# Causal attention on one core: masked score maxima taken for four heads at a time

**Profile.** How to read it: one execution, slowest core, us unless ns; L and a number is a source line. 1 busy time by engine, 2 the same in 40 slices (tenths; PEclk the granted TensorE clock), 3 DMA queues, 4 the chain that set the end, 5 groups by cost and what they waited for, 6 DMA issues and landing times. The chain is left out here.

```text
span 2138.7 us, 40039 instructions
## 1 busy us (share of the span) xinstructions
PE 1752.9 (82%) x10124; PEld 1026.5 (48%) x10125; DVE 1385.2 (65%) x3928; ACT 1037.2 (48%) x2062; POOL 510.3 (24%) x668
## 2 busy tenths in 40 slices
PE   5774599999969957888889889878739699999987
PEld 3442244444445534555445445447715355555544
DVE  4554577777625547778778778764444388888845
ACT  0222266666644537788778788763412122222221
POOL 0001211122213321210220220205427411221156
PEclk8986699999989978999999999999859899999999
DMA  4999554555436644332432432328712111111165
GB/s 130 204 216 197 99 97 91 92 96 99 68 102 205 213 152 76 76 91 59 88 77 56 91 88 53 79 57 261 252 61 66 55 57 56 54 54 58 42 208 156
DMA packets 427895, 231.72 MB, mean 108 GB/s; under 512 B 286820, under 2 KB 401900, under 8 KB 427756
## 3 DMA queue, kind: packets, MB, share of 16 engines
q1 hardware_dynamic: 406452, 162.23, 32.3%
q0 software_dynamic: 21376, 68.70, 11.0%
HBM read 150.69 MB, written 79.76 MB: 108 GB/s over the span
## 5 line engine op out<-in xcount | busy, mean ns | idle before, releaser
L723 ACT ACTIVATE xa_prob<-xa_neg,xa_nmax 128x512 f32<-128x512 f32 x512 | 356.9, 722 | 124.0 <-DVE xa_nmax L676 123.0
L676 DVE CUSTOM_DVE_ANT_0 xa_neg<-xa_sc,xa_bias 128x512 f32<-128x512 f32 x512 | 342.8, 687 | 89.1 <-PE xa_sc L623 74.2
L633 PE MATMUL xa_ptp<-k_ident,xa_prob 128*128 128x128 f32 x2048 | 321.3, 281 | 0.9 <-ACT xa_prob L723 0.6
L623 PE MATMUL xa_sc<-xa_ks,xa_qs 96*128 96x512 bf16 x512 | 204.1, 399 | 100.3 <-DVE xa_nmax L676 52.6
L984 DVE CUSTOM_DVE_ANT_0 sa_neg<-sa_sc,kf_causal 128x128 f32<-128x128 f32 (+3 forms) x512 | 232.6, 488 | 70.1 <-PE sa_sc L918 63.1
L633 PEld LDWEIGHTS xa_ptp<-k_ident,xa_prob 128*128 128x128 f32 x2048 | 249.3, 145 | 49.0 <-issue 5.7
L1018 ACT ACTIVATE sa_pT<-sa_st 128x512 f32<-128x512 f32 (+3 forms) x512 | 204.7, 439 | 131.6 <-PE sa_st L946 92.3
L1998 PE MATMUL ex_hp<-xk_w,ex_xgT 128*128 x576 | 261.3, 597 | 0.0
L709 ACT COPY xa_pT<-xa_ptp 128x512 f32<-128x512 f32 x320 | 183.2, 573 | 0.0
L918 PE MATMUL sa_sc<-sa_ks,sa_qs 96*128 96x128 bf16 (+3 forms) x512 | 154.4, 314 | 19.4 <-DMA sa_ks<-scratch_parts 17.9
L623 PEld LDWEIGHTS xa_sc<-xa_ks,xa_qs 96*128 96x128 bf16 x512 | 50.0, 98 | 238.2 <-DVE xa_nmax L676 152.1
(11 more groups left out here) (240 smaller groups left out, 2922.8 us busy)
## 6 DMA issues: line engine op xcount, KB each, us to landing
scratch_qkv<-ps_qkv SPq DMA_DIRECT2D x32, 384.0 KB, 3.4
scratch_parts<-ps_parts POOLq DMA_DIRECT2D x32, 384.0 KB, 3.4
scratch_parts<-pc_parts POOLq DMA_DIRECT2D x32, 384.0 KB, 2.6
scratch_ys<-ex_ysb SPq DMA_DIRECT2D x72, 128.0 KB, 1.7
ps_src<-scratch_qkv SPq DMA_DIRECT2D x128, 64.0 KB, 3.4
xa_mask<-in_mask_Bx1xSxS_ik_dram SPq DMA_DIRECT2D x8, 1024.0 KB, 9.3
rt_raw<-in_L_ffn_w_dram SPq DMA_DIRECT2D x16, 512.0 KB
sa_qs<-scratch_parts SPq DMA_DIRECT2D x32, 192.0 KB, 2.9
```

The lines of the kernel that those rows point to most:

```text
L623: nc.tensor.matmul(sc[:, j % NSC], qs[:, q % 2, h, t * P:(t + 1) * P], ks[:, q % 2, h], start=True, stop=True).then_inc(sc_done, 1)
L633: last = nc.tensor.transpose(ptp[:, i % NPT, kt * P:(kt + 1) * P], prob[:, i % NP_, kt * P:(kt + 1) * P], k["ident"][:])
L676: nc.vector.tensor_tensor_reduce(out=neg[:, j % NA], in0=sc[:, j % NSC], in1=bias[:, t], scale=-1.0, scalar=HUGE, op0=ALU.add, op1=ALU.min ...
L723: nc.scalar.activation(prob[:, j % NP_], neg[:, j % NA], ACT.Exp, bias=nmax[:, j % NM:j % NM + 1], scale=-1.0).then_inc(prob_done, 1)
```

**Old kernel.**

| | before |
|---|---|
| time, median of 3 | 2132.13 us |
| the profiled execution: its own time | 2140.33 us |
| its span | 2138.7 us |
| TensorE busy (matmul) | 1752.9 us (82%) |
| VectorE busy | 1385.2 us (65%) |
| ScalarE busy | 1037.2 us (48%) |
| GpSimd busy | 510.3 us (24%) |
| mean granted TensorE clock | 0.923 |

**Computes.**

```python
def _L0_attn_ref(inputs, W_qkv, b_qkv, W_out, b_out):
    x = inputs @ W_qkv + b_qkv
    x = x.reshape(Bv, HEADS, Sv, -1)
    q, k, v = jnp.split(x, 3, axis=-1)
    scale = (2 * HIDDEN) ** (-0.5)
    qk = jnp.einsum('bhse,bhte->bhst', q, k) * scale
    mask = jnp.triu(jnp.full((Sv, Sv), -jnp.inf, dtype=qk.dtype), k=1)
    attn = jax.nn.softmax(qk + mask, axis=-1)
    sa = jnp.einsum('bhst,bhte->bhse', attn, v).reshape(Bv, Sv, -1)
    return sa @ W_out + b_out
```

**Change tried.** The units' score matmuls are regrouped: at every fourth unit TensorE computes one query tile's scores of all four heads, one bank for each head. On the diagonal tile it first multiplies the triangular mask `later` with the identity and then adds the scores; the tiles before it are a matmul of their own. One `tensor_reduce` of VectorE takes the maxima of the four heads at once, and the next burst waits until it is done. The constants in `ks` become -1, as the maximum isn't negated any more. The float32 table `causal` and the buffer `neg` go. The first score matmul now waits for `later`.

```diff
-    k["causal"] = keep.sb("causal", [P, TT, S])
...
-                nc.gpsimd.memset(k["causal"][:], 0.0).then_inc(causal_0, 1)
...
-                pool.wait_ge(causal_0, 1)
-                nc.gpsimd.affine_select(out=k["causal"][:], in_=k["causal"][:], compare_op=ALU.is_ge,
-                                        fill=FILL, base=0, pattern=[[P, TT], [-1, S]],
-                                        channel_multiplier=1).then_inc(causal_1, 1)
-                pool.wait_ge(causal_1, 1)
...
-        sc = s.ps("sc", [P, NSC, S])
+        sc = s.ps("sc", [P, QUAD, S])
...
-                nc.gpsimd.memset(ks[DEPTH:DEPTH + NC].rearrange("p q h s -> p (q h s)"), 1.0).then_inc(later_done, 1)
+                nc.gpsimd.memset(ks[DEPTH:DEPTH + NC].rearrange("p q h s -> p (q h s)"), -1.0).then_inc(later_done, 1)
...
-                    wait_apart(pool, k, neg_done, b * UNITS + (q + 1) * QU)
+                    wait_apart(pool, k, max_done, (b * NQUAD + q + 1) * TT)
...
-                        if not (first and j < NSC):
-                            pe.wait_ge(neg_done, b * UNITS + j - NSC + 1)
-                        nc.tensor.matmul(sc[:, j % NSC, 0:W], qs[0:DEPTH, q, h, t * P:(t + 1) * P],
-                                         ks[0:DEPTH, q, h, 0:W], start=True, stop=True).then_inc(sc_done, 1)
+                            if first and j == 0:
+                                pe.wait_ge(later_done, 2)
+                        if jj % TT == 0:
+
+                            t = jj // TT
+                            diag, before = slice(t * P, (t + 1) * P), slice(0, t * P)
+                            if not (first and j == 0):
+                                pe.wait_ge(max_done, (b * NQUAD + q) * TT + t)
+                            for h in range(QUAD):
+                                rows = qs[0:DEPTH, q, h, diag]
+                                nc.tensor.matmul(sc[:, h, diag], later[:], k["identb"][:], start=True, stop=False)
+                                last = nc.tensor.matmul(sc[:, h, diag], rows, ks[0:DEPTH, q, h, diag],
+                                                        start=False, stop=True)
+                                if t > 0:
+                                    last = nc.tensor.matmul(sc[:, h, before], rows, ks[0:DEPTH, q, h, before],
+                                                            start=True, stop=True)
+                            last.then_inc(sc_done, 1)
...
-                            if first and i == 0:
-                                pe.wait_ge(later_done, 2)
...
-                        wait_apart(dve, k, sc_done, b * UNITS + j + 1)
-                        m = t * QUAD + h
-                        nc.vector.tensor_tensor_reduce(out=neg[:, j % NSC, 0:W], in0=sc[:, j % NSC, 0:W],
-                                                       in1=k["causal"][:, t, 0:W], scale=-1.0, scalar=HUGE,
-                                                       op0=ALU.add, op1=ALU.min, accum_out=nmax[:, q, m:m + 1]
-                                                       ).then_inc(neg_done, 1)
+                        if jj % TT == 0:
+                            t = jj // TT
+                            dve.wait_ge(sc_done, (b * NQUAD + q) * TT + t + 1)
+                            nc.vector.tensor_reduce(hmax[:, q, t * QUAD:(t + 1) * QUAD], sc[:, :, 0:(t + 1) * P], AX_X,
+                                                    ALU.max).then_inc(max_done, 1)
```

More of the change, by code:

```diff
@@ L138, in prepare_weights @@
             "loaded", "ident_z", "ident_1", "ident_ok", "identb_ok"))
-        turned, scaled, kept, causal_0, causal_1 = (s.sem(n) for n in (
-            "turned", "scaled", "kept", "causal_0", "causal_1"))
+        turned, scaled, kept = (s.sem(n) for n in ("turned", "scaled", "kept"))
         with nc.Block() as block:
@@ L746, in attention_causal @@
         s = Scope(nc, c, "sa")
-        NSC, NST, DEPTH = 4, 2, NS * HD
+        NST, DEPTH = 2, NS * HD
         QU = QUAD * TT
@@ L753, in attention_causal @@
         v = s.sb("v", [P, NQUAD, QUAD * TT, 32])
-        neg = s.sb("neg", [P, NSC, S])
-        nmax = s.sb("nmax", [P, NQUAD, TT * QUAD])
+        hmax = s.sb("hmax", [P, NQUAD, TT * QUAD])
         mrest, mrest2 = s.sb("mrest", [P, TT * QUAD]), s.sb("mrest2", [P, TT * QUAD])
@@ L769, in attention_causal @@
         o_out = [s.sem(f"o_out{i}") for i in range(2)]
-        (ones_done, later_0, later_done, sc_done, neg_done, m_step, mparts_done, mp_done, mrow_done, m_in, st_done,
+        (ones_done, later_0, later_done, sc_done, max_done, m_step, mparts_done, mp_done, mrow_done, m_in, st_done,
          exp_done, pv_done, oT_done, oturned, rsum_done, o_done) = (s.sem(n) for n in (
-            "ones_done", "later_0", "later_done", "sc_done", "neg_done", "m_step", "mparts_done", "mp_done",
+            "ones_done", "later_0", "later_done", "sc_done", "max_done", "m_step", "mparts_done", "mp_done",
             "mrow_done", "m_in", "st_done", "exp_done", "pv_done", "oT_done", "oturned", "rsum_done", "o_done"))
@@ L881, in wide @@
                         return a.rearrange("p (t h) -> p t h", h=QUAD)
-                    wait_apart(pool, k, neg_done, b * UNITS + (q + 1) * QU)
+                    wait_apart(pool, k, max_done, (b * NQUAD + q + 1) * TT)
                     if not (first and q == 0):
                         wait_apart(pool, k, mp_done, b * NQUAD + q)
-                    then(nc.gpsimd.tensor_copy(mp(0), wide(nmax[:, q])))
-                    then(nc.gpsimd.tensor_tensor(wide(mrest[:]), wide(nmax[:, q]), mp(0), ALU.subtract))
+                    then(nc.gpsimd.tensor_copy(mp(0), wide(hmax[:, q])))
+                    then(nc.gpsimd.tensor_tensor(wide(mrest[:]), wide(hmax[:, q]), mp(0), ALU.subtract))
                     then(nc.gpsimd.tensor_copy(mp(1), wide(mrest[:])))
@@ L911, in pe_steps @@
                     if j < UNITS:
-                        h, W = jj // TT, (t + 1) * P
                         if jj == 0:
```

**Estimate beforehand.** No engine alone was taken as the limit: TensorE and ScalarE exchange two score buffers. +1.0 us per quad (+29 us over 29 quads) and +5 us at the start sum to +34 us, shrunk a little: 2162 us, range 2124 to 2184.

**Effect.** The kernel now needs 3.0% more time.

The changed kernel takes 2197.59 us (median of 4 runs, 2196.56 to 2202.24), against 2132.31 us before in the same comparison: ratio 1.0304, 95% interval [1.0281, 1.0327], 65 us slower. The prediction had the direction, but 2162 us and a range up to 2184.

The account below looks back on a forecast made before the run.

Parts of the forecast that it names:

- No single engine sets the pace; TensorE and ScalarE hand two buffers to and fro: Steady part of the causal attention: no engine alone is the limit; TensorE and ScalarE exchange two score buffers, 11.1 us per quad.
- Masks: 16 matmuls at 0.06 us a quad, 0.9 us: TensorE in each steady quad: sixteen added mask matmuls, 0.06 us each, were to add 0.9 us.
- Bursts and masks cost about 1.5 us a quad, the maximum gives 0.5 us back: 1.0 us net: Each steady quad: ScalarE running dry in bursts and mask matmuls add 1.5 us, fewer maximum waits return 0.5: +1.0 us.
- the give-back of 0.5 us: TensorE's waits for VectorE's maxima, up to 39.9 us, mostly go; about half taken as real, 0.5 us per quad back.
- The prediction's walk through a quad: Stepping through one steady quad by the traced durations, which gave about 1.5 us more per quad before the 0.5 us back.
- The start costs 5 us, by the memsets and the single buffer: Start of the attention: scores wait for memsets until 235 us instead of 232.5, bursts and maxima alternate: estimated +5 us.
- the single buffer: Start of the attention: bursts and maxima alternate on one buffer at granted clock 0.50; part of the +5 us.
- The sum was shrunk by 4 us because such a walk overstates: Whole kernel: the sum of +34 us was shrunk a little for what the walk overstates, giving 2162 us.

**Why the prediction was half right: the direction held, the loss was twice as large.**

The main cause of the 65 us: the score matmuls, issued four heads at a time and made longer by the mask matmuls among them (8 to 12 matmuls, 0.5 to 1.1 us), keep TensorE from the transposed scores that feed ScalarE, which has two buffers and runs dry. The time for four heads of one batch (a quad) grew from 11.10 to 12.67 us; ScalarE's gaps in it grew by as much, from 3.70 to 5.31 us, and the largest new ones stand at these bursts. With the mask matmuls and the split at the diagonal left out of the changed kernel, 38 us of loss remained; with the bursts halved and all matmuls kept, 42 us came back; with the added matmuls alone, in the old order, the loss was 17 us. Neither part is the whole: in most quads, those at the full clock, the step is 11.02 us before, 11.66 with the bursts and the single maximum, 12.65 with the masks in them too, and 11.35 with the masks in the old order. That it is the number of two buffers which makes an absence cost so much is read from the waits; no run gave ScalarE a third.

- *No single engine sets the pace; TensorE and ScalarE hand two buffers to and fro.* Held, as far as the traces go: VectorE fell from 72% to 51% busy and the kernel still slowed, while the weight loads' wait for the exponentials grew from 59.5 to 74.7 us in 320. The Trainium skill ("Perfetto Trace Analysis", section "Optimizing Scalar/DVE Operations") says that grouping into larger operations helps throughput if the engine is saturated. This trace has the other case: VectorE was not saturated at 72%, grouping took its busy time from 229 to 165 us in 320, and the kernel as a whole got slower.
- *Masks: 16 matmuls at 0.06 us a quad, 0.9 us* (the product is 0.96; the 12 matmuls that the split at the diagonal adds are not in it). The spacing held: 459.67, 459.74, 459.80 in a burst after. The Trainium skill ("TensorE: Matmul & The Clock Gate", section "Back-to-back issue gap") gives about 81 ns for a sustained stream of weight load and 128-column matmul, and about 56 ns for the isolated gap; here the stream of such pairs runs at 0.06 us, and the measurement decides. The price of all 28 depends on the place: 0.32 us a quad one unit at a time, 0.72 us (12.67 - 11.95) inside the bursts, where they lengthen each absence.
- *Bursts and masks cost about 1.5 us a quad, the maximum gives 0.5 us back: 1.0 us net.* This is the term that was mis-sized: 1.57 us net. The pieces, by runs: 11.10 before, 12.44 with the score matmuls in bursts and the old sixteen maxima, 11.95 with the single maximum in their place, 12.67 with the masks. So the give-back of 0.5 us is there (0.49, measured within the bursts), and what costs is 1.34 + 0.72 = 2.06 us, not 1.5. The prediction's walk through a quad had the bursts with their masks too cheap. The split between the pieces is rougher than their sum, as the runs between had drops of the clock (below). At unit 12 a burst of 1.12 us stands directly behind a value product, and ScalarE waits 1.58 us; with that product one unit earlier the gap was 1.12 us and the quad 12.21, of which 0.19 us is also gained in the kernel before.
- *The start costs 5 us, by the memsets and the single buffer.* From the stage's beginning to the end of the third quad's maxima it cost 14.5 us (49.70 for 35.22). The memsets took what was foreseen, about 3 us: the first score matmul came 9.63 us after the stage's beginning, held by the mask, where it had come after 6.41 us. On the trace's own clock (232.0 us, before 232.5) this is hidden, as the stage began 3.8 us earlier in that execution. How much of it lasted is open: with the masks added in the old order the same wait stood, and the third quad was done after 35.75 us, only 0.5 us later than before. The term that was far too small is the single buffer, taken at some 2 us: from the first score to the end of the second quad's maxima it was 11.5 us (26.33 for 14.79). With no exponentials to work on, burst and maximum alternate at a granted clock of 0.50; from the first burst to the beginning of the second quad TensorE stood idle for the maxima 0.79 + 1.32 + 1.85 + 2.48 = 6.44 us. The step from first to second quad was 13.18 us for 7.44; with two pairs of banks it was 8.38.
- *The sum was shrunk by 4 us because such a walk overstates.* It understated; by its own terms the sum would have been 2166 us, still short.

With 1.63 us (the mean of all 29 quads; the first of them, partly at the lower clock, took 14.15 us for 10.51) in place of 1.0 (47 us) and 14.5 in place of 5 at the start the sum is 62 us, 2194; the rest, some 3 us (1.4 us at the end of the stage, 2.5 behind it, 3.8 less ahead of it, and the difference of profile and median), was in no term.

What stays open: why the bursts moved by one unit gained nothing (2198.01 us), although ScalarE then had longer exponentials to work on when a burst began. Weight loads then wait 14.3 us in 280 for the maximum, against 1.3 in the changed kernel, over 22 quads 0.6 us each, which is the size of the gain expected (0.4 to 0.8 us); but it was not taken apart.

**What to carry to other kernels.**

An instruction saved on an engine that is not the limit can be paid for by the engine that must rearrange its order for it. When two engines live on a pair of buffers, list what the feeding engine does between two refills: here absences longer than what the buffers held were gaps for the other, and two such blocks side by side cost more than the same work apart (a gap of 1.58 us for 1.12). The same added matmuls cost 0.32 us a quad strewn among the others and 0.72 us or more inside a block. Halving the group (two heads, two pairs of banks) kept most of the saving in instructions and gave back two thirds of the loss.

**What the runs showed of the hardware.**

The maximum over four banks at once took 2.29 us for 2048 columns and 0.69 us for 512, so (2.29 - 0.69) / 1536 = 1.04 ns for each further column. The masked sum with maximum before took 0.69 us for 512 columns and 0.28 us for 128, 1.07 ns for each further column, and another 0.08 us for each read of the accumulator.

In the kernel of bursts without masks TensorE's granted clock fell to the lower of its two levels for some 2 us in every sixth quad, and these quads were 1.5 us longer than the others (13.2 for 11.66). Its mean between 300 and 580 us was 0.98 there and 0.99 in the bursts with the old maxima; in the other kernels, the one before among them, it was 1.00. What made it fall is not shown: with the bursts two units later TensorE was busy for less of the time (82% for 87%) at 1.00. For the reckoning it matters: the masks in the bursts cost 0.72 us on the mean, but 12.65 - 11.66 = 0.99 us if the quads at the full clock are compared, as the kernel without them loses some time to the lower clock.
